# Combined maximum and its two columns ahead of the low part of the query projection on VectorE

### What is the reference?

```python
h = _layernorm(x, axis=-1) * (1 + ca) + sa
q_BSHK = jnp.einsum('BSE,EHK->BSHK', h, w_q)
k_BMHK = jnp.einsum('BSE,EHK->BSHK', h, w_k)
v_BMHK = jnp.einsum('BSE,EHK->BSHK', h, w_v)
logits_BSHM = jnp.einsum('BSHK,BMHK->BSHM', q_BSHK, k_BMHK) / math.sqrt(Kq)
probs_BSHM = jax.nn.softmax(logits_BSHM + mask, axis=3)      # mask is causal
out_BSHK = jnp.einsum('BSHM,BMHK->BSHK', probs_BSHM, v_BMHK)
x = x + ga * jnp.einsum('BSHK,EHK->BSE', out_BSHK, w_o)
...
```

### What does the change do?

In step 1 of a pass (`M_AT` is 2, so `i == M_AT - 1` is step 1; `PROJECT_AT` is 0, 1, 3, 4, so step 1 has the low part of the first query projection) VectorE issues `split_max(it, 1)` ahead of `low_part(it + 1, 1 - par, 1)` instead of behind it. In the other steps nothing is moved, and no instruction is added or taken away.

```diff
                         if m < 0 and cur:
                             maxima(it, STEPS + m)
+                        if i == M_AT - 1 and cur:
+                            split_max(it, 1)
                         if nxt and i in PROJECT_AT:
                             low_part(it + 1, 1 - par, PROJECT_AT.index(i))
-                        if i == M_AT - 1 and cur:
-                            split_max(it, 1)
                         if i == 4 and prv:
                             invert(it - 1, 1)
```

### Where does the old version spend its time?

The page is one execution under the profiler, slowest core; times in us unless marked ns, Lnnn a source line. Parts: engine busy times, 40 slices in busy tenths (PEclk is TensorE's granted clock), DMA queues, the critical chain, the costliest instruction groups (busy, mean ns, idle before and its releaser), DMA issues. The chain is left out here.

```text
span 1600.7 us, 27390 instructions
## 1 busy us (share of the span) xinstructions
PE 1475.2 (92%) x9278; PEld 856.4 (54%) x9281; DVE 1180.4 (74%) x2223; ACT 694.2 (43%) x1207; POOL 376.6 (24%) x543
## 2 busy tenths in 40 slices
PE   5999999999999999999999999999997649999995
PEld 3454555454555545455555454545543428778783
DVE  7867677878677787877777879796774655555788
ACT  4654444444444444464444444444442524334221
POOL 1101000001001010000000101017840027557573
PEclk9999999999999999999999999999998659999998
DMA  9100000000000000000000000001100526557312
GB/s 355 77 2 2 2 2 2 2 2 2 2 1 2 1 2 2 2 2 2 2 2 2 1 2 2 2 5 41 43 24 1 148 67 198 172 168 192 104 53 81
DMA packets 111834, 70.79 MB, mean 44 GB/s; under 512 B 32672, under 2 KB 103904, under 8 KB 111712
## 3 DMA queue, kind: packets, MB, share of 16 engines
q1 hardware_dynamic: 103376, 51.98, 11.2%
q0 software_dynamic: 8192, 16.79, 3.7%
q10 hardware_dynamic: 144, 0.39, 0.1%
HBM read 32.70 MB, written 35.65 MB: 43 GB/s over the span
## 5 line engine op out<-in xcount | busy, mean ns | idle before, releaser
L1109 DVE TENSOR_REDUCE part_max<-ps_mx 128x2 f32<-128x256 f32 (+1 forms) x379 | 363.3, 959 | 179.1 <-PE ps_mx L542 111.9
L870 ACT ACTIVATE probs_t<-ps_st 128x1024 f32<-128x1024 f32 (+3 forms) x384 | 311.5, 811 | 409.4 <-PE ps_st L522 365.6
L441 POOL TENSOR_SCALAR_AFFINE_SELECT probs_t<-probs_t 128x256 f32<-128x256 f32 x256 | 113.1, 442 | 1012.0 <-ACT probs_t L870 1011.7
L567 PE MATMUL ps_o<-probs_t,v_two 128*64 128x512 f32 (+3 forms) x1536 | 331.2, 510 | 0.1
L1179 DVE TENSOR_TENSOR sums<-sums,probs_t 128x1024 f32<-128x1024 f32 (+3 forms) x256 | 218.7, 854 | 31.7 <-POOL probs_t L441 26.1
L522 PE MATMUL ps_st<-q_hi,k_hi 64*128 64x512 f32 (+2 forms) x768 | 174.3, 450 | 1.4 <-DVE part_max L1109 1.4
L522 PEld LDWEIGHTS ps_st<-q_hi,k_hi 64*128 64x128 f32 x768 | 71.7, 183 | 190.3 <-issue 154.7
L567 PEld LDWEIGHTS ps_o<-probs_t,v_two 128*64 128x64 f32 x1536 | 78.9, 135 | 142.4 <-issue 105.8
L538 PE MATMUL ps_mx<-k_hi,q_hi 64*128 64x256 f32 (+1 forms) x758 | 136.8, 357 | 12.9 <-DVE part_max L1109 9.3
L1644 POOL DMA_INDIRECT fetched<-sorted_y,slot x128 | 122.2, 955 | 69.5 <-issue 38.4
L522 PE MATMUL ps_st<-shift,ones_r 64*128 64x512 f32 (+2 forms) x768 | 134.1, 345 | 0.0
(11 more groups left out here) (313 smaller groups left out, 2405.3 us busy)
## 6 DMA issues: line engine op xcount, KB each, us to landing
sorted_h<-h_first SPq DMA_DIRECT2D x24, 512.0 KB, 6.1
rows<-sorted_h SPq DMA_DIRECT2D x48, 256.0 KB
sorted_y<-y_rows SPq DMA_DIRECT2D x48, 256.0 KB, 2.4
xs<-in_L_attn_x_BSE SPq DMA_DIRECT2D x4, 512.0 KB, 9.7
inv_row<-inv_parts SPq DMA_DIRECT2D x128, 4.0 KB
raw<-in_L_ffn_gate_w SPq DMA_DIRECT2D x8, 256.0 KB, 3.1
raw<-in_L_ffn_up_w SPq DMA_DIRECT2D x8, 256.0 KB, 3.4
raw<-in_L_ffn_down_w SPq DMA_DIRECT2D x8, 256.0 KB, 4.0
```

Of the source, the lines that this page charges most:

```text
L441: nc.gpsimd.affine_select(out=d, in_=d, compare_op=ALU.is_ge, fill=0.0, base=0, pattern=[[0, 2], [1, P]], channel_multiplier=-1).then_inc( ...
L567: last = mm(ps_o[cols, off:BANK], v_two[:, p // 2 % 2, kb, p % 2, cols], probs_t[:, u % RING, hd, off:BANK], start=(kb == 0), stop=(kb == ...
L870: nc.scalar.activation(probs_t[:, u % RING, :, off:BANK], ps_st[:, u % 2, :, off:BANK], ACT.Exp).then_inc(exp_done, 1)
L1109: nc.vector.tensor_reduce(part_max[:, :, m], banks[:, :, 0:n], AX.X, ALU.max, negate=True).then_inc(max_done, 1)
```

### How long did it take before?

| what | value |
|---|---|
| time before, median of 3 runs | 1599.62 us (1597.04 to 1602.89) |
| the profiled execution's own time | 1602.42 us |
| its span in the profile | 1600.7 us |
| TensorE (PE), matmuls, busy | 1475.2 us (92%) |
| VectorE (DVE) busy | 1180.4 us (74%) |
| ScalarE (ACT) busy | 694.2 us (43%) |
| GpSimd (POOL) busy | 376.6 us (24%) |
| granted TensorE clock, mean over the span | 0.968 |

### What did the forecast say?

The prediction took TensorE to bound the kernel through attention. About 0.08 us saved in each of 30 to 32 passes made 2.5 us, 0.16%, for a forecast of 1597.1 us, between 1592.5 and 1601.5.

### Faster or slower?

Change in run time: -0.43%.

The kernel became faster: 1592.66 us against 1599.17 us (medians of 5 runs each), ratio 0.9957 with a 95% interval of 0.9944 to 0.9970. That is 6.5 us, or between 4.8 and 9.0 us by the interval. The profiled execution took 1592.04 us, its span is 1590.0 us, and the mean granted TensorE clock is 0.973 (0.968 before). VectorE's busy time is nearly what it was, 1176.1 us (1180.4 before), as the change leaves its work alone.

What follows compares the result with a forecast made beforehand.

Steps and rivals of the forecast that it cites:

- TensorE waits there for VectorE, for both pieces, and what is gained stays: Ahead of the transposes TensorE waits for both VectorE pieces, 0.64 us each time; the gain stays, being on TensorE's path.
- The minimum starts 0.03 us behind the reduction and the three small operations end 1.83 us after its start: On VectorE the minimum starts near 631.80 us, about 0.03 us behind the reduction; the three small operations end near 632.37.
- The low part then ends at 2.46 to 2.52 us: On VectorE, now behind the small operations, the low part ends at about 633.00 to 633.06 us, 0.05 to 0.11 earlier.
- The change can only fill idle time: On VectorE ahead of the transposes: both pieces and their sum stay unaltered; only idle time, 0.16 us, can be filled.
- The sum, 0.08 us in each of 30 to 32 passes, 2.5 us, 1597.1 us: Over attention: 30 to 32 passes at about 0.08 us gain 2.5 us, 0.16%, for a time of 1597.1 us.
- The way to the other side: Waits for the reduction and of TensorE outweigh the 0.16 us filled: 0.1 us net in each of 32 passes, 1602.8 us.

### Why was the prediction wrong?

The main cause of the measured gain is that VectorE's chain ahead of TensorE's transposes ends 0.13 us earlier in an ordinary pass, since the minimum now runs in time in which VectorE waited for ScalarE, and that TensorE then follows 0.05 us closer behind the low part than behind a small operation: 0.18 us together in the pass looked at, 0.186 us a pass over 14 passes. Over the whole of attention the two profiles differ by 5.1 us, apart from one fall of the clock told below. With an extra operation put into the same idle time of the new order the load moved back from 2.50 to 2.62 us after the reduction, and the kernel took 1598.55 us against 1600.23 for the old one; the same operation in the old order cost nothing (1599.59 us). The interval of the former, ratio 0.9974 to 1.0001, just includes no gain at all; over 14 passes it kept 0.074 us of the 0.186.

- **TensorE waits there for VectorE, for both pieces, and what is gained stays.** Right in the ordinary pass: the wait fell from 0.64 to 0.42 us, and the pass became shorter by as much as the weight load moved, 0.18 to 0.19 us. It did not hold in all passes. In the second and the nineteenth the load moved 0.56 us and the pass became no shorter, since ScalarE, which loads its table there (1.28 us), copied the turned maxima no earlier.
- **The minimum starts 0.03 us behind the reduction and the three small operations end 1.83 us after its start.** Right: 1.26 and 1.84 us (the last record ends at 629.66 us).
- **The low part then ends at 2.46 to 2.52 us.** Mis-sized: it ended at 2.44 us. The forecast let it begin at or just ahead of the end of the second column's record. It began 0.09 us after that column's start, while the record runs for 0.17 us. The old order has such an overlap too: its minimum began at 632.54 us, 0.08 us ahead of the end of the low part's record (631.93 + 0.69). Added up from recorded durations the chain loses this overlap; taken as a whole, 1.18 us from 631.93 to 633.11, and put behind a start at 1.26 us, it gives the 2.44 us. The Trainium skill's page "Perfetto Trace Analysis", section "Optimizing Scalar/DVE Operations", says of the fixed overhead of a VectorE operation's data access that the profiled latency is about twice the time for which it keeps the engine busy, because the half for the write's acknowledgement overlaps with the next instruction. By that rule an independent operation would begin about halfway through a record that is little more than this overhead; the trace agrees, 0.09 of 0.17 us.
- **The change can only fill idle time.** This step failed. It kept the distance from VectorE's last end to TensorE's start as it was, 0.14 us to the first transpose. But the change also decides which operation is last. Up to the weight load it is 0.11 us behind a column of 128x8 and 0.06 us behind the low part of 128x512; with the minimum alone moved, and a column last again, it was 0.11 us once more. That is 0.05 us of the 0.18 us, which the forecast put at nothing; what makes the difference is not shown.
- **The sum, 0.08 us in each of 30 to 32 passes, 2.5 us, 1597.1 us.** Too small by more than half: 0.18 us were gained in an ordinary pass, 0.13 us by the earlier end where 0.05 to 0.11 were forecast, and 0.05 us by the closer hand-off. The time came out at 1592.66 us, at the low edge of the range, and 0.43% faster where within 0.3% was called likeliest.
- **The way to the other side, a dearer wait for the reduction and a dearer second wait of TensorE.** The first cost 0.03 us, the second nothing that shows. A loss shows in the eighteenth pass, where no idle time stood ahead of the low part and the load came 0.13 us later; in the first and the 26th pass, without idle time too, it came 0.04 and 0.06 us earlier.

One part of the difference between the two profiles is something else. From the reduction of the first pass to that of the last they differ by 6.62 us (46.81 to 1197.50 us before, 46.66 to 1190.73 after), and 1.54 us of that lie in the eighteenth pass alone. There the profile before has a mean granted clock of 0.77 over the 7.30 us from 667.70 us, a mean between the two levels of 1.2 and 2.4 GHz. In the 4 us from 668.00 us, in which the clock fell, TensorE was busy for 2.81 us. The profile after has 1.00 in the 7.30 us from its reduction, though TensorE was busy for 2.71 us in the 4 us from 664.00. The kernel with the minimum alone ahead has the same 0.77 there and is as fast as the changed kernel, so the gain doesn't need it. Whether every execution of a kernel has it or not stays open, with one profile each. Without it 5.1 us are left in attention, inside the measured interval of 4.8 to 9.0 us.

The 1.4 us from there to the measured 6.5 are not accounted for. Behind the last reduction, where the change moves nothing, the two profiles differ by another 3.9 us: 403.2 us before and 399.3 after. In the four kernels of the experiments this part took 399.3 us (minimum alone ahead), 399.8 (extra operation behind the low part), 401.2 (extra operation in the old order) and 402.6 (extra operation ahead of the minimum). It is shorter in the three kernels with the gain, but with one profile of each it stays open whether that goes with the change.

### What carries over to other kernels?

When an engine waits for two pieces of work of another, whichever ends last, look at the idle time of that engine ahead of them and put there the piece whose input is ready first; a single short operation of a chain may be enough, as the minimum alone brought the whole gain. Size such a move from starts to starts, not from recorded ends: a short operation held VectorE for 0.09 us of its record of 0.17 us, and as the last of the chain it released TensorE 0.11 us after its recorded end, the low part 0.06 us after. Count the passes that have the idle time, and that wait for this engine alone: in one pass without it the same reordering cost 0.13 us, and where ScalarE was last, 0.56 us of an earlier start gained nothing.

### What did the hardware show beside this?

GpSimd's select of 128x256 took 0.49 us in the pass before the change and 1.22 us after it, because VectorE's adding of 128x768, with both inputs in SBUF, now starts with it; the adding took 0.95 us in place of 1.16. The Trainium skill's page "SBUF — State Buffer", section "SBUF: two separate sides", says that VectorE and GpSimd share a port pair as an exclusive lock, also a VectorE operation with two SBUF inputs against a GpSimd operation that reads SBUF, and that whichever starts first keeps it for the whole instruction. The traces fit that in both orders: before, the select starts 0.15 us ahead of the adding and the adding is longer, and after, they start together and the select is longer. Neither is waited for in time to matter: with the adding pushed 0.47 us later, and the select at 0.41 us, the kernel still took 1593.96 us.
